# Unread products on TensorE at the seams of stages in a twelve-stage decoder kernel

## The chip, the core and the metric

The kernel runs on one core of a Trainium2 chip. The metric is the device time of one execution in microseconds, as a median over runs. The core has five engines that run their own instruction streams and meet at semaphores: TensorE (PE, matrix products into PSUM), VectorE (DVE), ScalarE (ACT), GpSimd (POOL) and SyncE (SP, which issues DMAs). PE's weight loads are shown as PEld. PE's clock has two levels, 1.2 and 2.4 GHz, shown in the profile as a granted clock of 0.5 and 1.

## What is computed

A post-norm decoder of four layers on x of 8 x 256 x 256 (2048 tokens, width 256) with a context of 8 x 120 x 192. Each layer has self-attention, cross-attention and a feed-forward part, and behind each of the twelve x = layernorm(x + part(x)).

```python
x = _layernorm(x + _L0_attn_ref(x, ...))       # 16 heads of 16
x = _layernorm(x + _L0_xattn_ref(x, ctx, ...)) # one head of 256
x = _layernorm(x + _L0_ffn_ref(x, ...))        # 8 experts, top 1
x = _layernorm(x + _L1_attn_ref(x, ...))       # causal, rotary
x = _layernorm(x + _L1_xattn_ref(x, ctx, ...))
x = _layernorm(x + _L1_ffn_ref(x, ...))        # 32 experts, top 4
x = _layernorm(x + _L2_attn_ref(x, ...))       # causal, latent keys
x = _layernorm(x + _L2_xattn_ref(x, ctx, ...)) # ternary weights, int8 activations
x = _layernorm(x + _L2_ffn_ref(x, ...))        # product keys, gathered experts
x = _layernorm(x + _L3_attn_ref(x, ...))       # state space layer with a norm of its own
x = _layernorm(x + _L3_xattn_ref(x, ctx, ...)) # 8 heads of 64
x = _layernorm(x + _L3_ffn_ref(x, ...))        # piecewise linear GELU
```

## The kernel before

The program keeps x transposed in SBUF (`xT`, 128 partitions x 2 x 2048 f32) and runs the stages L0a, L0x, L0f, L1a, L1x, L1f, L2a, L2x, L2f, L3a, L3x, L3f one after the other (a for self-attention, x for cross-attention, f for feed-forward). A stage is a series of `nc.Block()`s. In a block each engine has its own function, and the order within an engine is as written; at the end of a block stands a barrier of all engines, for which each engine first finishes all that it has been given. So nothing of the next block starts before the slowest engine is through.

The blocks that the change touches:

- `Norm.pe` (line 149) is PE's part of every layer norm, 13 in all: one in each stage and one of L3a's own (`L3a_own`). It goes over four chunks of 512 columns. For each it multiplies with the matrix of means twice: the mean of y (L165), and, once ScalarE has squared the differences, the variance (L173). Behind the last variance ScalarE takes Ln, Exp and Square (L192, L194, L196) and VectorE runs three steps (L214, L216, L218) that write `xT`. Then comes the barrier of the block: L235 in `norm_stage`, L691 in `attention_stage`, L1180 in `heads_stage`.
- `heads_stage` (L0a, L1a, L1x, L2a) has four blocks. L805 projects queries, keys and values, and SP lays the heads out through DRAM; the block ends when these transfers have landed. L1030 computes scores to find their maxima: PE masks (L989, L992) and multiplies (L1044), VectorE clears `MC` (L1058) and takes maxima (L1072, L1074), and PE turns them (L1052). L1096 is the attention: scores again, transposed (L1120), exponentials on ScalarE (L1152), values (L1135), VectorE normalises, SP lays the result into `ATc`. L1180 has the output projection (L1194) in `produce` and the norm.
- `attention_stage` (L0x, L3x): the block at L512 first waits for copies by GpSimd (L521, L522, `xs_ready`), computes the scores of two units (L536), and then loops over turning (L549), the next scores, values (L564) and, once per sequence, the output turn (L575). ScalarE's exponentials are L601.
- `bitnet_stage` (L2x): in one block four ternary layers (L1964), each waiting for its quantised input from VectorE (`bit_q`, L1945) and for the banks to be evacuated by ScalarE (`bit_lin`, L1985). Then the fused attention (block L2049; PE waits for `xs_ready` before L2067, then L2073, L2079, L2084), and the ternary feed-forward (block L2147: hidden layer L2167 behind `bit_q`, down layer L2176 behind `qh_ready`).

The constants `const` are f32: the identity (128 columns), the matrix of means (128), cosines (256), sines (256) and one column of epsilon.

Of the kernel before, what the change touches and what calls it, by code (L numbers as in the profile page):

```python
# [23 lines left out]
BANK = 512  # L24
# [107 lines left out]
NCH = T // CH  # L132


class Norm:
# [17 lines left out]
    def pe(self, pe, produce=None):  # L153

        s, nc, ps = self.c.sig, self.nc, self.c.psum
        for i in range(NCH + 2):
            if produce and i < NCH:
                produce(i)
            n = i - 1
            if 0 <= n < NCH:  # L160
                pe.wait_ge(s["y_ready"].sem, s["y_ready"].at(n + 1))
                if self.fed and n >= 2:
                    pe.wait_ge(s["d_ready"].sem, s["d_ready"].at(n - 1))
                for j in range(DH):
                    mm = nc.tensor.matmul(ps[:, self.banks(n)[0], :], self.c.mean, self.cols(self.y, n)[:, j, :], start=(j == 0), stop=(j == DH - 1))  # L165
                mm.then_inc(s["mean_ready"].sem, 1)
            n = i - 2
            if n >= 0:
                pe.wait_ge(s["sq_ready"].sem, s["sq_ready"].at(n + 1))
                if self.fed and n >= 2:  # L170
                    pe.wait_ge(s["x_ready"].sem, s["x_ready"].at(n - 1))
                for j in range(DH):
                    mm = nc.tensor.matmul(ps[:, self.banks(n)[1], :], self.c.mean, self.d2[:, n % 2, j, :], start=(j == 0), stop=(j == DH - 1))  # L173
                mm.then_inc(s["var_ready"].sem, 1)

    def act(self, act):
        s, nc, ps = self.c.sig, self.nc, self.c.psum
# [74 lines left out]
def attention_stage(nc, c, name):  # L252
# [55 lines left out]
    with ExitStack() as ctx:  # L308
# [174 lines left out]
        with ExitStack() as part:  # L483
# [22 lines left out]
            def loop(eng, body):  # L506

                with eng.Fori(0, B // 2 - 1) as n:
                    body(n)
                body(B // 2 - 1)  # L510

            with nc.Block() as block:  # L512
# [13 lines left out]
                def _(pe):  # L526
# [52 lines left out]
                    def body(n):  # L579
                        for h, u, v in pair_units():  # L580
                            turn(n, h, u, v)
                            nxt = later(n, v, 2)
                            if nxt:
                                scores(*nxt)
                            mix_values(n, h, u, v)
                            if u == U - 1:
                                outputs(n, h)
                    scores(0, 0, 0, 0)
                    scores(0, 1 // U, 1 % U, 1)
                    loop(pe, body)  # L590

                @block.scalar
# [143 lines left out]
def heads_stage(nc, c, name):  # L736
# [14 lines left out]
    with ExitStack() as ctx:  # L751
# [261 lines left out]
        with ExitStack() as part:  # L1013
# [16 lines left out]
            with nc.Block() as block:  # L1030
                @block.tensor
                def _(pe):
                    for i, (kind, k) in enumerate(order):
                        bank = 4 * (i % 2)
                        f = freed(i - 2)
# [52 lines left out]
        with ExitStack() as part:  # L1088
# [7 lines left out]
            with nc.Block() as block:  # L1096
# [14 lines left out]
                def _(pe):  # L1111
# [13 lines left out]
                    def values(u):  # L1125
# [4 lines left out]
                        for n, (k0, kn, q0, qn, col) in enumerate(key_pairs(x)):  # L1130
                            vt = k0 // KN
                            o0 = n * P if keys == "causal" else col
                            for h in range(4):
# [3 lines left out]
                                                      start=(n == 0 or keys != "causal"), stop=(n == 1 or keys != "causal"),  # L1137
                                                      skip_group_check=True)
                        mm.then_inc(s["av_done"].sem, 1)
                    scores(0)  # L1140
                    for u in range(NU):
                        if u + 1 < NU:
# [34 lines left out]
        with ExitStack() as part:  # L1177
            y = V[:, :, :].rearrange("p t d -> p (t d)")[:, 0:DH * T].rearrange("p (j t) -> p j t", j=DH)
            norm = Norm(nc, c, name + "_norm", y, part, fed=True)
            with nc.Block() as block:  # L1180
                @block.tensor
                def _(pe):
                    def produce(n):
# [4 lines left out]
                        for o in range(DH):  # L1188
                            for g in range(DH):
                                if mix:  # L1190
                                    src = ATc[:, g, :].rearrange("p (t s q) -> p s t q", s=B, q=16)[:, 2 * n:2 * n + 2]
                                else:
                                    src = ATc[:, g, n * CH:(n + 1) * CH]
                                mm = nc.tensor.matmul(ps[:, 4 + 2 * (n % 2) + o, :], w["wo"][:, g * D + o * P:g * D + o * P + P],  # L1194
                                                      src, start=(g == 0), stop=(g == DH - 1))
                        mm.then_inc(s["out_ready"].sem, 1)
                    norm.pe(pe, produce)

                @block.scalar
# [658 lines left out]
def bitnet_stage(nc, c, ins):  # L1858
# [9 lines left out]
    with ExitStack() as ctx:  # L1868
# [16 lines left out]
        with ExitStack() as part:  # L1885
# [5 lines left out]
            with nc.Block() as block:  # L1891
                @block.sync
                def _(sp):
                    sp.dma_start(wb[:, :], ins["L2x_w"]).then_inc(s["even_landed"].sem, 16)
                    sp.wait_ge(s["even_landed"].sem, s["even_landed"].at(16))
                    c.prefetch(sp, name)
# [51 lines left out]
        with ExitStack() as part:  # L1948
# [5 lines left out]
            with nc.Block() as block:  # L1954
                @block.tensor
                def _(pe):
# [13 lines left out]
                    pe.wait_ge(s["bit_q"].sem, s["bit_q"].at(2))  # L1970
                    pe.wait_ge(s["bit_lin"].sem, s["bit_lin"].at(1))
                    layer("txt", 2, qx, 4, CH, 0).then_inc(s["bit_mm"].sem, 1)
                    pe.wait_ge(s["bit_q"].sem, s["bit_q"].at(3))
                    pe.wait_ge(s["bit_lin"].sem, s["bit_lin"].at(2))
                    layer("img", 3, qc, 2, HC, 0).then_inc(s["bit_mm"].sem, 1)
                    pe.wait_ge(s["bit_q"].sem, s["bit_q"].at(4))
                    pe.wait_ge(s["bit_lin"].sem, s["bit_lin"].at(3))
                    layer("att0", 4, qc, 2, HC, 0)
                    layer("att1", 4, qc, 2, HC, 2).then_inc(s["bit_mm"].sem, 1)

# [56 lines left out]
        with ExitStack() as part:  # L2037
# [11 lines left out]
            with nc.Block() as block:  # L2049
# [9 lines left out]

                @block.tensor  # L2060
                def _(pe):

                    with pe.Fori(0, B // 2) as n:
                        for h in range(2):
# [74 lines left out]
        with ExitStack() as part:  # L2139
# [7 lines left out]
            with nc.Block() as block:  # L2147
# [6 lines left out]

                @block.tensor
                def _(pe):
                    pe.wait_ge(s["bit_q"].sem, s["bit_q"].at(1))
                    for n in range(NCH):
                        for f in range(FT):
                            if n or f >= 4:  # L2160
                                pe.wait_ge(s["hidden"].sem, s["hidden"].at(n * FT + f - 3))
                            for j in range(2 * DH):
                                if j < DH:
                                    rhs = qf[:, j, n * CH:(n + 1) * CH]
                                else:
                                    rhs = qa[:, j - DH, 2 * n:2 * n + 2].unsqueeze(2).broadcast_to([P, 2, SEQ])
                                mm = nc.tensor.matmul(ps[:, f % 4, :], qv["f1"][:, j * F + f * P:j * F + f * P + P], rhs,  # L2167
                                                      start=(j == 0), stop=(j == 2 * DH - 1))
                            mm.then_inc(s["hidden_pe"].sem, 1)
                    for n in range(NCH):  # L2170
                        for f in range(FT):
                            pe.wait_ge(s["qh_ready"].sem, s["qh_ready"].at(n * FT + f + 1))
# [791 lines left out]
def program(nc, ins, out):  # L2964
    c = Core()
    with ExitStack() as ctx:
# [15 lines left out]
        c.masks = viewb  # L2982
        c.before, c.ones, c.one = viewb["before"], viewb["ones"], viewb["one"]
        c.eps = view["eps"]
        c.heads = {k: nc.dram_tensor("heads_" + k, (HEADS * HD, T), F32).ap() for k in "qk"}
        c.slots_x = nc.dram_tensor("slots_x", (32 * 256 + 4 * T, D), F32).ap()
        c.slots_y = nc.dram_tensor("slots_y", (32 * 256 + P, D), F32).ap()
# [190 lines left out]
```

## Time and profile before

| | |
|---|---|
| median of 3 runs | 3611.88 us (3603.92 to 3612.37) |
| the profiled execution | 3609.49 us |
| its span, first to last instruction | 3607.3 us |
| mean granted clock of PE | 0.817 |
| busy: PE, PEld | 70%, 45% of the span |
| busy: DVE, ACT, POOL | 49%, 27%, 25% |

A busy share is the share of the span in which the engine executes. PE's ends are modelled, since matmuls are pipelined. An idle time has a releaser, the instruction whose semaphore came last; PEq and a line means PE's own sequencer at the barrier of the block at that line.

### The profile page before, as it was taken

The numbers are of one execution on the slowest core, as the hardware profiler recorded it, in microseconds if no ns is written. First come the engines' busy times: TensorE is split into PE (matmuls) and PEld (weight loads), VectorE is DVE, ScalarE is ACT, GpSimd is POOL, SyncE is SP. The second block draws the span as 40 slices with busy tenths as digits, with TensorE's granted clock in tenths as the row PEclk, the third lists the DMA queues.
The fourth block names the chain that finished last, engine by engine and source line by source line (L and its number), as shares of the span: only waits on it lengthen the run. The fifth ranks groups of instructions, "written<-read, shape, count | busy, mean of one in ns | idle before, by whom it ended". The sixth has DMA issues, their size and how long they took to land. (4 is left out here: it accounts for less than half of the span.)

```text
span 3607.3 us, 39849 instructions
## 1 busy us (share of the span) xinstructions
PE 2512.2 (70%) x13803; PEld 1629.9 (45%) x13803; DVE 1780.6 (49%) x4647; ACT 966.8 (27%) x1991; POOL 897.9 (25%) x859
## 2 busy tenths in 40 slices
PE   6787399797766527358762566777777755988665
PEld 3535288454443316224431325666666542475222
DVE  4634100456455412246546576656565364233887
ACT  0223022102303202020331233343433323233323
POOL 1100100310000240430000007777777401000332
PEclk9998599799988768677985588989898877857777
DMA  6300245140031136432010015222222100000000
GB/s 158 112 10 18 79 177 195 49 90 10 16 75 24 41 126 189 130 80 53 14 52 18 0 44 120 54 58 55 57 57 60 28 23 23 1 0 0 0 0 23
DMA packets 116663, 209.29 MB, mean 58 GB/s; under 512 B 38439, under 2 KB 67879, under 8 KB 112912
## 3 DMA queue, kind: packets, MB, share of 16 engines
q1 hardware_dynamic: 63344, 102.69, 10.5%
q0 software_dynamic: 53152, 104.45, 9.9%
q8 instruction: 96, 1.57, 0.2%
q14 instruction: 71, 0.58, 0.1%
HBM read 240.40 MB, written 49.09 MB: 80 GB/s over the span
## 5 line engine op out<-in xcount | busy, mean ns | idle before, releaser
L2668 POOL DMA_INDIRECT L2f_G<-in_L2f_table,L2f_idx x512 | 521.3, 1018 | 231.8 <-issue 155.2
L2725 PE MATMUL psum<-L2f_G,L2f_diag 128*128 128x256 f32 x1024 | 301.8, 460 | 170.0 <-ACT L2f_diag L2795 169.9
L2725 PEld LDWEIGHTS psum<-L2f_G,L2f_diag 128*128 128x128 f32 x1024 | 234.1, 234 | 235.4 <-ACT L2f_diag L2795 193.4
L2903 DVE CUSTOM_DVE_ANT_0 L2f_junk<-L2f_G,L2f_X 128x256 bf16<-128x256 f32 x512 | 183.1, 421 | 254.1 <-DMA L2f_G<-in_L2f_table,L2f_idx 254.0
L2795 ACT ACTIVATE L2f_diag<-const,L2f_actd 128x128 f32<-128x128 f32 x528 | 161.2, 387 | 24.6 <-DVE L2f_actd L2917 24.6
L1624 PE MATMUL psum<-L3f_h,weights 128*128 128x512 f32 x128 | 102.3, 952 | 72.4 <-DVE L3f_h L1673 72.4
L989 PE MATMUL psum<-constb 128*128 128x256 bf16 x512 | 82.8, 287 | 82.9 <-ACT L2a_PT L1152 24.3
L2358 POOL DMA_INDIRECT slots_x<-L1f_rows,L1f_put x64 | 61.5, 961 | 246.1 <-ACT L1f_rows L2400 227.2
L2702 PE MATMUL psum<-xT,L2f_mw 128*128 128x256 f32 x512 | 122.7, 383 | 0.0
L1468 PE MATMUL psum<-L0f_xeT,L0f_we 128*128 128x256 f32 x480 | 108.9, 386 | 0.9 <-DVE L0f_xeT L1503 0.9
L2547 POOL DMA_INDIRECT L1f_g<-slots_y,L1f_get x64 | 61.4, 959 | 187.0 <-ACTq L2542 167.8
L1481 PE MATMUL psum<-L0f_we,L0f_h 128*128 128x256 f32 x480 | 106.1, 379 | 0.0
L2702 PEld LDWEIGHTS psum<-xT,L2f_mw 128*128 128x128 f32 x512 | 97.2, 193 | 13.1 <-issue 0.2
L1152 ACT ACTIVATE L1a_PT<-psum 128x1536 f32<-128x1536 f32 x32 | 46.4, 1451 | 207.7 <-PE psum L1120 207.7
L824 PE MATMUL psum<-xT,weights 128*128 128x512 f32 x192 | 90.0, 632 | 16.0 <-PEq L235 11.0
L989 PEld LDWEIGHTS psum<-constb 128*128 128x128 bf16 x512 | 41.5, 100 | 129.9 <-ACT L2a_PT L1152 32.9
L1468 PEld LDWEIGHTS psum<-L0f_xeT,L0f_we 128*128 128x128 f32 x480 | 93.1, 194 | 14.4 <-issue 1.3
L2788 ACT ACTIVATE L2f_actd<-L2f_dots 128x9 f32<-128x9 f32 (+1 forms) x64 | 13.5, 211 | 316.0 <-DVE L2f_dots L2903 315.9
L1624 PEld LDWEIGHTS psum<-L3f_h,weights 128*128 128x128 f32 x128 | 33.5, 284 | 141.0 <-DVE L3f_h L1673 109.4
L1481 PEld LDWEIGHTS psum<-L0f_we,L0f_h 128*128 128x128 f32 x480 | 90.1, 190 | 11.7
L1495 ACT ACTIVATE L0f_h<-psum,L0f_we 128x256 f32<-128x256 f32 x120 | 50.4, 471 | 155.3 <-PE psum L1468 155.3
L2004 POOL PARTITION_ALL_REDUCE L2x_gm<-L2x_mx x4 | 1.4, 357 | 349.8 <-issue 324.1
(668 smaller groups left out, 5475.9 us busy)
## 6 DMA issues: line engine op xcount, KB each, us to landing
L1f_we<-in_L1f_w SPq DMA_DIRECT2D x32, 384.0 KB, 3.5
slots_x<-zeros POOLq DMA_DIRECT2D x16, 512.0 KB, 11.7
L1f_xe<-slots_x SPq DMA_DIRECT2D x32, 256.0 KB, 3.6
slots_y<-L1f_ye SPq DMA_DIRECT2D x32, 256.0 KB, 2.2
L2f_G<-in_L2f_table,L2f_idx POOLq DMA_INDIRECT x512, 2.7
L2x_wb<-in_L2x_w SPq DMA_DIRECT2D x1, 4096.0 KB, 12.2
L0f_xe<-slots_x SPq DMA_DIRECT2D x15, 256.0 KB, 8.9
slots_y<-L0f_ye SPq DMA_DIRECT2D x15, 256.0 KB, 9.2
```

Of the source, the lines that this page charges most:

```text
L824: mm = nc.tensor.matmul(dst, wt[rows, j * m + g * P:j * m + g * P + P], source[rows, j, bass.ds(col, n)], start=(k == 0), stop=(k == len(t ...
L989: nc.tensor.matmul(out, c.one, m.broadcast_to([P, 2, P]), start=True, stop=False, skip_group_check=True)
L1468: mm = nc.tensor.matmul(ps[:, f // 2, (f % 2) * TILE:(f % 2 + 1) * TILE], we[:, k, j * F + f * P:j * F + f * P + P], xeT[:, k, j, :], star ...
L1481: mm = nc.tensor.matmul(ps[:, 6 + k, q * D:(q + 1) * D], h[:, k, f, q * P:(q + 1) * P], we[:, k, W2 + f * D:W2 + (f + 1) * D], start=(f == ...
L1624: mm = nc.tensor.matmul(ps[:, 4 + o, :], w["w2"][:, f * D + o * P:f * D + o * P + P], h[:, f, :], start=(f == 0), stop=(f == FT - 1))
L2358: nc.gpsimd.indirect_dma_start(out=c.slots_x[:, :], out_offset=bass.IndirectOffsetOnAxis(ap=put[:, t, k:k + 1], axis=0), in_=rows[:, t, :] ...
L2547: nc.gpsimd.indirect_dma_start(out=g[:, t, k, :], out_offset=None, in_=c.slots_y[:, :], in_offset=bass.IndirectOffsetOnAxis(ap=get[:, t, k ...
L2668: nc.gpsimd.indirect_dma_start(out=G[:, h, k, :], out_offset=None, in_=ins["L2f_table"], in_offset=bass.IndirectOffsetOnAxis(ap=IDX[:, t, ...
L2702: mm = nc.tensor.matmul(ps[:, UP_BANK + i % 2, chunk(g)], wt[:, j * F + f * P:j * F + f * P + P], c.xT[:, j, chunk(k)], start=(j == 0), st ...
L2725: mm = nc.tensor.matmul(ps[:, MIX_BANK + t % 2, 0:D], diag[:, i % 2, k, :], row[:, D:2 * D], start=(h == 0 and k == 0), stop=(h == HEADS - ...
L2795: e = nc.scalar.activation(diag[:, i % 2, k, :], c.ident, ACT.Copy, scale=act_d[:, i % 2, k:k + 1])
L2903: e = V.tensor_tensor_reduce(out=junk[:, k, :], in0=row[:, 0:D], in1=X[:, t % 3, :], scale=1.0, scalar=0.0, op0=ALU.mult, op1=ALU.add, acc ...
```

## The change

A new helper issues n products of the f32 identity (128x128, stationary) with the first 512 columns of the constants, into a PSUM bank whose content nobody needs any more or that is overwritten later. Nobody reads them and no semaphore is raised by them. They are called

- at the end of PE's part of every norm (11 products, bank 3, or 1 where the norm is fed by a projection),
- at the start of the heads' score block (22 in L0a, 6 in L1a, 15 in L1x, 9 in L2a), of the heads' attention block (5), and of the heads' output block (11),
- in L0x and L3x before the first scores (5) and before the loop (7),
- in L2x between ternary layers (6 and 16), where the two waits also change their order, so that the products stand between them, and at the start of the fused attention (9), of the hidden layer (24) and before the down layer (15).

```diff
@@ Norm.pe
                     mm = nc.tensor.matmul(ps[:, self.banks(n)[1], :], self.c.mean, self.d2[:, n % 2, j, :], start=(j == 0), stop=(j == DH - 1))
                 mm.then_inc(s["var_ready"].sem, 1)
+        self.c.idle_products(self.banks(NCH - 1)[0], 11)
@@ attention_stage, block L512
+                    c.idle_products(4, 5)
                     scores(0, 0, 0, 0)
                     scores(0, 1 // U, 1 % U, 1)
+                    c.idle_products(4, 7)
                     loop(pe, body)
@@ heads_stage, block L1030
                 def _(pe):
+                    c.idle_products(7, {"L0a": 22, "L1a": 6, "L1x": 15, "L2a": 9}[name])
                     for i, (kind, k) in enumerate(order):
@@ heads_stage, block L1096
+                    c.idle_products(7, 5)
                     scores(0)
@@ heads_stage, block L1180
+                    c.idle_products(0, 11)
                     norm.pe(pe, produce)
@@ bitnet_stage, ternary layers
                     layer("txt", 2, qx, 4, CH, 0).then_inc(s["bit_mm"].sem, 1)
+                    pe.wait_ge(s["bit_lin"].sem, s["bit_lin"].at(2))
+                    c.idle_products(7, 6)
                     pe.wait_ge(s["bit_q"].sem, s["bit_q"].at(3))
-                    pe.wait_ge(s["bit_lin"].sem, s["bit_lin"].at(2))
                     layer("img", 3, qc, 2, HC, 0).then_inc(s["bit_mm"].sem, 1)
+                    pe.wait_ge(s["bit_lin"].sem, s["bit_lin"].at(3))
+                    c.idle_products(7, 16)
                     pe.wait_ge(s["bit_q"].sem, s["bit_q"].at(4))
-                    pe.wait_ge(s["bit_lin"].sem, s["bit_lin"].at(3))
                     layer("att0", 4, qc, 2, HC, 0)
@@ bitnet_stage, block L2049
                 def _(pe):
+                    c.idle_products(7, 9)
 
                     with pe.Fori(0, B // 2) as n:
@@ bitnet_stage, block L2147
                 def _(pe):
+                    c.idle_products(7, 24)
                     pe.wait_ge(s["bit_q"].sem, s["bit_q"].at(1))
...
                             mm.then_inc(s["hidden_pe"].sem, 1)
+                    c.idle_products(7, 15)
                     for n in range(NCH):
@@ program
+        def idle_products(bank, n):
+
+            for _ in range(n):
+                nc.tensor.matmul(c.psum[:, bank, :], c.ident, const[:, 0:BANK], start=True, stop=True)
+        c.idle_products = idle_products
```

## Rows read from the trace of the kernel before

**Rows 1.** The core's span and clock; from the page, PE's share and the clock in 40 slices
```profile
core 0: 3607.3 us, clock 0.817
PE 2512.2 (70%) x13803; PEld 1629.9 (45%) x13803; DVE 1780.6 (49%) x4647; ACT 966.8 (27%) x1991; POOL 897.9 (25%) x859
PEclk9998599799988768677985588989898877857777
```

**Rows 2.** Waits of PE, whole span: engine, line, releaser: us in total, times, longest
```profile
PE psum L1194 <- PEq L1096: 17.5, 3, 6.1
```

**Rows 3.** Timeline of PE, products of 512 f32 columns: start, us, operation, records
```profile
980.16 3.60 PE L1194 MATMUL psum<-L1a_ATc,weights 128*128 128x512 f32 x8
983.59 1.88 PE L165 MATMUL psum<-L1a_V,const 128*128 128x512 f32 x4
...
3385.55 3.78 PE L1624 MATMUL psum<-L3f_h,weights 128*128 128x512 f32 x4 [3.10 <-DVE L3f_h L1673]
```

**Rows 4.** Timeline of the seam from L0a's norm to L0x
```profile
231.54 1.96 PE L173 MATMUL psum<-L0a_norm_d,const 128*128 128x512 f32 x4 [1.76 <-DVE xT L218]
...
237.03 1.23 DVE L218 SCALAR_TENSOR_TENSOR xT<-L0a_V,L0a_norm_newton 128x1024 f32<-128x1024 f32 x1
...
238.92 2.07 PE L341 MATMUL psum<-xT,weights 128*128 x2 [5.43 <-PEq L1180]
```

**Rows 5.** Windows behind seams: length, busy PE, PEld, DVE, ACT, POOL; then PEclk, DMA
```profile
704.80:710.70 5.90, 5.87 (x7) 2.52 (x8) 4.13 (x1) 0.00 (x0) 5.90 (x2) 0.50 0.59 203
962.50:966.70 4.20, 4.17 (x5) 1.85 (x6) 0.00 (x0) 1.27 (x1) 0.00 (x0) 0.50 0.01 3
...
71.30:75.80 4.50, 4.50 (x38) 2.45 (x39) 3.60 (x2) 0.00 (x0) 0.00 (x0) 0.50 0.00 0
1094.30:1103.20 8.90, 6.79 (x56) 3.68 (x60) 1.71 (x3) 3.75 (x2) 0.00 (x0) 0.50 0.01 2
```

**Rows 6.** Timeline of the start of L0a's score block
```profile
71.28 1.86 PE L992 MATMUL psum<-constb 128*128 128x512 bf16 x4 [10.73 <-PEq L805]
72.16 3.47 DVE L1058 MEMSET L0a_MC<- 128x4096 f32 x1 [11.15 <-PEq L805]
73.07 2.09 PE L1044 MATMUL psum<-L0a_K,L0a_Q 32*128 32x128 f32 x32
...
75.67 9.05 DVE L1074 TENSOR_REDUCE L0a_MC<-psum 128x16 f32<-128x2048 f32 x4
```

**Rows 7.** Timeline of PE at the start of L1x's attention block
```profile
1094.22 2.08 PE L1120 MATMUL psum<-L1x_Q,L1x_K 32*120 32x256 f32 x16 [2.65 <-PEq L1030]
```

**Rows 8.** Timeline of PE at the start of L1a's output block
```profile
962.53 9.21 PE L1194 MATMUL psum<-L1a_ATc,weights 128*128 128x512 f32 x16 [6.05 <-PEq L1096]
```

**Rows 9.** Timeline of PE at the start of L3x's attention block
```profile
3123.66 1.95 PE L536 MATMUL psum<-L3x_Kc,L3x_Qc 64*128 64x120 f32 x16 [2.91 <-POOL L3x_Kc L522]
3127.28 1.10 PE L549 MATMUL psum<-const,L3x_Pr 128*120 128x128 f32 x4 [1.67 <-ACT L3x_Pr L601]
```

**Rows 10.** Timeline of PE and ACT in L2x: last ternary layers, fused attention, hidden, down
```profile
1948.03 3.36 PE L1964 MATMUL psum<-L2x_qc,L2x_qw 128*128 128x480 bf16 x8 [4.19 <-ACT L2x_Fu L1985]
1951.43 2.19 ACT L1985 ACTIVATE L2x_img<-psum,weights,L2x_osc 128x960 f32<-128x960 f32 x2 [3.54 <-PE psum L1964]
1961.35 3.38 PE L1964 MATMUL psum<-L2x_qc,L2x_qw 128*128 128x480 bf16 x8 [9.96 <-DVE L2x_qc L1945]
1968.50 0.68 PE L2067 MATMUL psum<-const,L2x_kb 128*120 128x128 f32 x2 [3.76 <-POOL L2x_kb L2057]
...
2058.36 1.04 PE L2167 MATMUL psum<-L2x_qf,L2x_qw 128*128 128x512 bf16 x2 [14.54 <-DVE L2x_dv L2207]
...
2095.75 4.89 PE L2176 MATMUL psum<-L2x_qh,L2x_qw 128*128 128x512 bf16 x12 [7.59 <-DVE L2x_qh L1945]
```

**Rows 11.** Windows of L3x's loop and of L2x's fused attention, columns as in rows 5
```profile
3151.30:3291.20 139.90, 120.27 (x581) 101.91 (x582) 44.67 (x98) 54.21 (x235) 7.85 (x10) 0.50 0.00 0
1956.90:2045.00 88.10, 50.11 (x152) 30.14 (x152) 45.34 (x119) 20.87 (x82) 7.39 (x16) 0.50 0.00 0
```

## The prediction, made before the change was run

> **What bounds the kernel now.** I first read the page's shares: TensorE (PE) is busy 70% of the span and its granted clock sits between 0.5 and 1 (mean 0.817), so no engine bounds the whole; the program is a string of short stages with a barrier after each, and each stage has its own limit [rows 1]. The mean clock of 0.817 means that (1 - 0.817) x 2 = 37% of the span, some 1320 us, ran at 1.2 GHz, the rest at 2.4 GHz. Next I read the list of waits for PE: what releases PE at a seam is its own sequencer at the barrier (PEq and the line of the block), with pauses of 5 to 11 us [rows 2, 4, 6]. Then the price of a product, then the time order of instructions at one seam of each kind, then the granted clock just behind these seams. The question at each seam is: does PE have free time there, how long, and what starts when PE is done?
>
> **The price of one product.** A product that nobody reads is a 128x128 f32 stationary times 512 f32 columns. Norm and output products have this very shape, and each is two records. Eight records took 3.60 us, four took 1.88 us, so four records, two products, cost 1.72 us and one product 0.86 us at 2.4 GHz [rows 3]. At 1.2 GHz four records took 3.78 us, so one product costs about 1.7 us [rows 3]. Behind a pause PE comes back at 1.2 GHz; in three such starts it ran dense work at that level for 4.5, 4.2 and 5.9 us [rows 5]. A train of N products behind a long pause so costs 0.86 N + 2.3 us, half of a 4.6 us slow start being lost. The diff adds 13 x 11 + 52 + 20 + 44 + 24 + 22 + 9 + 39 = 353 products, 304 us at full clock.
>
> **A barrier waits for all of PE's work.** The order matters more than the count. Products at the end of a block must be finished before the barrier opens for all engines. Products at the start of a block run after the barrier, when the pause is over, and the block's real products queue behind them.
>
> **Norm ends (13 norms, 11 products each).** The last variance pair starts at 231.54 and leaves PE free 1.72 us later, at 233.26; VectorE's last step ends at 238.26 and the next stage's PE begins at 238.92 [rows 4]. So the free time is 5.0 us and the 11 products need 9.5 us: they end at 242.9, and the barrier comes about 4.5 us later than now. This happens in all 13 norms, which end alike: 58 us. The gain: PE starts the next stage at 1.2 GHz now (in L1a busy for 5.87 of 5.90 us, half of which is 2.9) [rows 5]. Where a stage opens with PE's projections or routing I take 2 us back, between 0 and that 2.9; with 10 of 13 cases 20 us in all. In the other three (behind the L2a norm, L3a's own norm and the last) another engine works first or nothing follows. Net **+38 us**.
>
> **Before the heads' scores (22, 6, 15, 9 products).** The pause of 10.73 us in L0a lies before the barrier; PE's first record stands right behind it [rows 6]. Now VectorE is ready 4.4 us after PE starts (a memset of 3.47 us, then the first maximum at 75.67) and this hides PE's first unit [rows 6]. With the train, VectorE waits for 0.86 N + 2.3 + 2.0 (that unit, 3.95 us at 1.2 GHz, at full clock) - 4.4 = 0.86 N - 0.1 us. Over 52 products that is 44 us. The units that follow ran slow before in part; I give back 1.5 us a stage (bounds 0 and 2.3, a slow start's half), 6 us. Net **+38 us**.
>
> **Before the heads' attention (5 products, four stages).** Each train costs 0.86 x 5 + 2.3 = 6.6 us behind the barrier; ScalarE and VectorE wait for scores. What it returns: in L1x PE ran 8.9 us at 1.2 GHz with 6.79 us busy [rows 5, 7], half of which, 3.4 us, is the most; ScalarE's exponentials pace part of it, so 2.8. Net 3.8 x 4 = **+15 us**.
>
> **Before the output projections (11 products, four stages).** In L1a the barrier opens and PE starts at once at 962.53; the idle 6.05 us is before the barrier [rows 8]. A train costs 11.8 us and returns 2.1 us (4.17 us busy at 1.2 GHz, [rows 5]). Net 4 x 9.7 = **+39 us**.
>
> **L0x and L3x attention (5 and 7 products).** In L3x PE waits 2.91 us for GpSimd's copies, of which the barrier itself takes 0.7 (238.26 to 238.92, rows 4) and 2.2 lie behind it, then 1.67 us for ScalarE between the two trains [rows 9]. 4.3 - 2.2 plus 6.0 - 1.7 is 6.4 us; both stages, with a microsecond returned, **+12 us**.
>
> **L2x.** Six products stand behind the wait for the evacuation of the layer before, which was the last thing waited for (4.19 us, released by ScalarE): 5.2 + 2.3 - 1.5 (the layer's 3.36 us at full clock) = +6. Sixteen stand before the last layers: PE then waits for VectorE's quantised input, 9.96 us in all, of which 2.2 us go by before ScalarE's evacuation of 2.19 us ends: 13.8 + 1 - 7.7 - 1.7 = +5. Nine in front of the fused attention: of PE's 3.76 us of idle time some 2.2 go to such an evacuation and 0.7 to the barrier, so I let 1 us be free: 7.7 - 1 + 0.3, a part of a slow start, = +7. Twenty-four in front of the hidden layer: 22.9 against the 14.54 us less some 2 that lie before the barrier opens, less 2 returned = +8. Fifteen in front of the down layer: 12.9 against 7.59 = 5.3, of which about 2 vanish since VectorE fills four buffers ahead = +3 [rows 10]. Sum **+29 us**.
>
> **The sum.** 38 + 38 + 15 + 39 + 12 + 29 = 171 us. The profiled execution took 3609.5 us (2.4 us under the median of the runs), so 3609.5 + 171 = 3780 us, 4.7% slower. Bounds: if the full clock returns nothing, 20 + 6 + 11 + 8 + 1 + 7 = 53 us more, 3833 us; if every return is twice what I take, 3727 us.
>
> **Rivals.** (1) *Half price.* A product costs 0.43 us, one record, perhaps because it loads the same weights again. Then 11 products are 4.7 us and fit the norms' 5.0 us, so the norms give 20 us back; the trains behind barriers still cost: by the same formulas, with 4.6 us at 0.86 us each first, scores +16, attention +6, outputs +19, L0x and L3x +2, L2x +3. Sum +26, 3636 us. For it: each count times 0.43 is close to the pause it stands at (22 is 9.5 of 10.7 us, 11 is 4.7 of 5.4). Against it: the measured price, from the same shape with a constant stationary operand [rows 3]. 6%.
> (2) *L3x keeps the full clock.* Its loop runs nearly all at 1.2 GHz although PE is busy 120.27 of 139.90 us [rows 11]. If the 12 products carry it in at 2.4 GHz and it stays, half of PE's time goes, at most 60 us: 3720 us. Against: the stage was granted full clock for a moment and lost it again. 9%.
> (3) *Not slower: the clock never falls again.* If leaving each seam at full clock keeps PE there through the stages, the three long slow stretches L3x, L2x's attention (50.11 of 88.10 us busy, [rows 11]) and the rest pay. It decides where PE's busy time at 1.2 GHz shrinks by 342 us, half of which is the 171 us; L3x and L2x's attention together hold 170, so the dips inside L2f, L3a and L3f must go as well, which hold no added product. At that point 3610 us, and down to about 3560 us. 3%. The Trainium skill (TensorE: Matmul & The Clock Gate, section "Why this matters for your kernels") asks for no long idle gaps between bursts of matmuls; by that rule the change is right in kind, and its time would be this rival's. The trace agrees at the seams, where a fall follows each pause, and not inside L3x [rows 5, 11].
> (4) *The change does nothing*, because products whose result nobody reads are dropped on the way: 3612 us. Nothing in the trace speaks for it. 2%.
>
> **Chances and range.** The forecast has 80%. Its own spread is 3727 to 3833. Rivals 1, 3 and 4 (11%) lie below 3700 and are left out; rival 2 is in. Range 3700 to 3830. A measurement of this kernel can tell about 0.3% from no change. Slower by more than that: forecast and rivals 1 and 2, 95%; within: rival 4, 2%; faster: rival 3, 3%.
>
> **What would show it.** The page should have some 706 more PE records of a new line, 0.43 us apart at full clock. At a norm's end PE, not VectorE, should be the last to finish, with the next stage 9.5 rather than 5.0 us behind the last variance product. In the scores stage of L0a VectorE's first maximum should come some 23 us behind the barrier and not 4.4. The mean clock should rise a little, to about 0.84, while the span grows. Wrong would be: single records, a seam that keeps its length, or the L3x loop at clock 1.

## The result, and the profile after

The changed kernel took 3782.61 us (median of 8 runs, 3776.37 to 3795.73) against 3614.79 us for the kernel before beside it: a ratio of 1.0468, 95% interval 1.0450 to 1.0486. That is 169 us slower; 171 were forecast, as 3780 us. Where microseconds stand beside a ratio, here and below, they are the ratio's difference from 1 times 3613 us. A train is the run of added products at one place.

The profiled execution took 3791.26 us. First come the core's span and clock, then lines of the page: the engines' shares, the clock in 40 slices, and the group of the added products (line L3000: records, busy us, mean ns, idle time before them).

```profile
core 0: 3789.0 us, clock 0.846
...
PE 2782.4 (73%) x14509; PEld 1742.5 (46%) x14509; DVE 1779.1 (47%) x4647; ACT 965.8 (25%) x1991; POOL 900.8 (24%) x859
...
PEclk9999599899998768768996698988889887957868
...
L3000 PE MATMUL psum<-const 128*128 128x512 f32 x706 | 342.4, 645 | 84.9 <-PEq L808 38.5
```

Against [rows 1] PE has 706 more records, so no product is dropped on the way. The clock rose from 0.817 to 0.846, while the span grew by 181.7 us. PE's busy time grew by 270.2 us, but the products are 342.4 of it: by these modelled ends all other products became 72 us cheaper. So the clock did return something; it cost more than it returned.

The seam from L0a's norm to L0x, timeline of PE and VectorE (start, us, engine, line, operation, records):

```profile
262.80 1.96 PE L173 MATMUL psum<-L0a_norm_d,const 128*128 128x512 f32 x4 [1.76 <-DVE xT L219]
264.59 9.60 PE L3000 MATMUL psum<-const 128*128 128x512 f32 x22
...
268.29 1.23 DVE L219 SCALAR_TENSOR_TENSOR xT<-L0a_V,L0a_norm_newton 128x1024 f32<-128x1024 f32 x1
...
274.84 1.55 PE L342 MATMUL psum<-xT,weights 128*128 x3 [0.65 <-PEq L1185]
```

VectorE is done at 269.52 and L0x starts at 274.84, 0.65 us behind the last product. From the last variance pair to the next stage it was 7.38 us [rows 4] and is 12.04.

The windows of that train and of the start of L0x, and two in L3x's attention block; columns as in [rows 5]:

```profile
265.00:274.70 9.70, 9.19 (x22) 3.80 (x20) 3.40 (x4) 1.74 (x3) 0.00 (x0) 1.00 0.00 0
274.80:281.00 6.20, 6.16 (x15) 2.82 (x16) 0.00 (x0) 1.99 (x3) 0.00 (x0) 1.00 0.11 27
...
3306.50:3319.00 12.50, 10.05 (x84) 7.75 (x82) 6.44 (x15) 5.59 (x28) 1.57 (x2) 1.00 0.01 1
3325.80:3465.80 140.00, 120.39 (x583) 102.09 (x582) 44.70 (x98) 54.09 (x235) 7.85 (x10) 0.50 0.00 0
```

L0x now opens at granted clock 1.00, as meant. L3x's loop begins at 1.00 and then runs 140 us at 0.50, as in the kernel before [rows 11].

Trains behind a barrier or a wait, timeline of PE and DVE: L0a's scores, L1a's scores, L1a's output block, L2a's scores, L2x's last layers.

```profile
71.94 21.32 PE L3000 MATMUL psum<-const 128*128 128x512 f32 x44 [10.92 <-PEq L808]
72.82 3.47 DVE L1062 MEMSET L0a_MC<- 128x4096 f32 x1 [11.34 <-PEq L808]
93.09 1.03 PE L995 MATMUL psum<-constb 128*128 128x512 bf16 x4
95.37 4.49 DVE L1078 TENSOR_REDUCE L0a_MC<-psum 128x16 f32<-128x2048 f32 x2 [19.07 <-PE psum L1048]
...
824.39 6.83 PE L3000 MATMUL psum<-const 128*128 128x512 f32 x12 [3.50 <-PEq L808]
...
1009.19 12.58 PE L3000 MATMUL psum<-const 128*128 128x512 f32 x22 [5.58 <-PEq L1100]
...
1768.41 10.14 PE L3000 MATMUL psum<-const 128*128 128x512 f32 x18 [15.13 <-PEq L808]
...
2075.61 7.11 PE L3000 MATMUL psum<-const 128*128 128x512 f32 x12 [4.10 <-ACT L2x_Fu L1993]
2086.62 15.70 PE L3000 MATMUL psum<-const 128*128 128x512 f32 x32 [2.28 <-ACT L2x_img L1993]
2102.16 1.78 PE L1970 MATMUL psum<-L2x_qc,L2x_qw 128*128 128x480 bf16 x8
```

The pause in front of L0a's scores is still 10.92 us (10.73 in [rows 6]): the train didn't fill it, it was put behind it. The first maximum comes 23.4 us after PE starts instead of 4.4, and VectorE's 19.07 us of idle time is released by PE. The last ternary layer costs 1.78 us, not 3.38 [rows 10]; the 16 products in front of it take 15.70.

The two profiled executions compared by stage and block, each from its first instruction to that of the next, in us:

| part | forecast | before to after |
|---|---|---|
| 13 norm ends | +58 | +4.66 at the seam above; 4.3 to 4.7 each, +57.9 in all (57.8 in norms_only) |
| return in the stages behind norms | -20 | -2.1 L0x, -4.1 L0f, -3.1 L1a, -0.9 L1x, -4.2 L1f, -1.7 L2a, -0.3 L2f, 0 L3a, -2.0 L3x, -1.6 L3f: -20 |
| heads' scores | +38 | +18.5, +0.4, +14.6, +6.9: +40.4 |
| heads' attention | +15 | +4.3, +2.3, +5.3, +5.4: +17.3 |
| output projections | +39 | +56.2 with the norm end in the block, less 4 x 4.7: +37.5 |
| L0x, L3x attention | +12 | +7.8, +0.7: +8.5 |
| L2x layers, fused, feed-forward | +11, +7, +11 | +11.6, +6.9, +11.5: +30 |
| sum | +171 | +172 |

The two spans differ by 181.7 us, 10 more. Of these 7.5 are L1f's experts, 156.7 to 164.2 us, whose time lay between 147.7 and 165.5 in the twelve profiles of this study, in no order with the edits. The median of the runs, +169, is the better figure for the whole.

### The profile page after: what moved, and what is told of

Same layout as the page of the kernel before. It is cut to its first block and busy times, and to the rows that moved or that the text cites. A ratio compares the mean times of both kernels' runs of the same rounds, so it can differ in the third digit from the quotient of the medians.

```text
span 3789.0 us, 41259 instructions
## 1 busy us (share of the span) xinstructions
PE 2782.4 (73%) x14509; PEld 1742.5 (46%) x14509; DVE 1779.1 (47%) x4647; ACT 965.8 (25%) x1991; POOL 900.8 (24%) x859
## 3 DMA queue, kind: packets, MB, share of 16 engines
q8 instruction: 102, 1.67, 0.2%
## 5 line engine op out<-in xcount | busy, mean ns | idle before, releaser
L3000 PE MATMUL psum<-const 128*128 128x512 f32 x706 | 342.4, 645 | 84.9 <-PEq L808 38.5
L3000 PEld LDWEIGHTS psum<-const 128*128 128x128 f32 x706 | 144.7, 208 | 271.2 <-issue 263.6
L1487 PEld LDWEIGHTS psum<-L0f_we,L0f_h 128*128 128x128 f32 x480 | 90.2, 190 | 11.6
```

What stands on the lines that cost most here:

```text
L1487: mm = nc.tensor.matmul(ps[:, 6 + k, q * D:(q + 1) * D], h[:, k, f, q * P:(q + 1) * P], we[:, k, W2 + f * D:W2 + (f + 1) * D], start=(f == ...
L3000: nc.tensor.matmul(c.psum[:, bank, :], c.ident, const[:, 0:BANK], start=True, stop=True)
```

## Experiments

The computation is whole in all of them: only products that nobody reads are added, and two waits in L2x change their order. That swap stays in every edit but l3x_loop. It costs nothing that can be seen: in heads_only it stands in L2x without any product, and the block of the ternary layers took 44.23 us against 44.22.

**norms_only**: the helper is called at the end of the norms and nowhere else. Diff against the kernel after, cut:

```diff
-                    c.idle_products(4, 5)
-                    c.idle_products(4, 7)
-                    c.idle_products(7, {"L0a": 22, "L1a": 6, "L1x": 15, "L2a": 9}[name])
...
         self.c.idle_products(self.banks(NCH - 1)[0], 11)
```

> Only the 11 products at the end of each of the 13 norms; none of the others. Theory (the train of 9.5 us outlasts the 5.0 us that the norm's tail leaves to PE, and the barrier waits for it): 13 x 4.5 = 58 us, less 20 us that the full clock returns in the next stages = +38 us over the kernel before, 3653 us. Rival (the barrier does not wait for the products, only the next block's PE work queues behind them): stages that open with another engine would lose nothing, 10 x 4.5 - 20 = +25 us. Rival (half price): 20 us faster.

Measured: 3646.95 us, ratio 1.0105 (1.0069 to 1.0141), +38 us (25 to 51). In the trace the 13 norm ends grew by 57.8 us, and the first blocks of the stages behind them gave back 21. The first rival, that the barrier doesn't wait for the products, would give +25 us, at the edge of the interval; the trace rules it out, since the seams behind L2a's norm and behind L3a's own, where VectorE works first, grew by 4.7 and 4.3 us as well. The term stands with both its halves.

**heads_only**: the calls of the heads' score, attention and output blocks alone, where the change puts them. Diff against the kernel after, cut:

```diff
-        self.c.idle_products(self.banks(NCH - 1)[0], 11)
-                    c.idle_products(4, 5)
...
                     c.idle_products(7, {"L0a": 22, "L1a": 6, "L1x": 15, "L2a": 9}[name])
```

> Only the trains at the start of the three blocks of the four heads stages (22, 6, 15, 9; 5; 11 products). Theory: they start when the pause is over and are added to the path almost whole: 38 + 15 + 39 = +92 us, 3707 us. From the trace of the changed kernel, where L1a's scores grew by 0.4 us and not by 4, I would now say 85. Rival (the parts only cost this much together, since each finds the clock at a different level alone): off by over 15 us.

Measured: 3705.44 us, ratio 1.0259 (1.0221 to 1.0296), +94 us. The interval (80 to 107 us) holds both the forecast's 92 and the 85 to which I had lowered it, for a reason that did not hold: L1a's scores grew by 2.8 us here and by 0.4 in the changed kernel. Scores, attention and outputs grew by 42.8, 18.2 and 36.8 us in the profile, against 40.4, 17.3 and 37.5 there, so the trains cost nearly the same alone.

**heads_moved**: the same 116 products, ahead of the three barriers instead of behind them. Diff against heads_only:

```diff
@@ heads_stage, end of the projections
+                    c.idle_products(7, {"L0a": 22, "L1a": 6, "L1x": 15, "L2a": 9}[name])
@@ start of the scores
-                    c.idle_products(7, {"L0a": 22, "L1a": 6, "L1x": 15, "L2a": 9}[name])
@@ end of the scores
+                    c.idle_products(0, 5)
@@ start of the attention
-                    c.idle_products(7, 5)
@@ end of the attention
+                    c.idle_products(7, 11)
@@ start of the output projection
-                    c.idle_products(0, 11)
```

> The same 116 products as in the run with the heads' trains alone, each train moved to the end of PE's function in the block before, so ahead of the barrier and inside the pause (bank 7, 0 and 7). Theory (place, not count, decides): scores' trains outlast their pauses by 8.9, 2.3, 5.8 and 2.8 us, attention's by 2.3 us each, outputs' by 4.5 us each: 20 + 9 + 18 = 47 us, less the 25 us that the full clock returns = +22 us, some 70 us less than with the trains behind the barrier. Rival (what counts is only how much PE has to do): the same +92 us.

Measured: 3641.55 us, ratio 1.0080 (1.0052 to 1.0108), +29 us. Timeline around the start of L0a's scores, and the train at the end of that block:

```profile
61.06 19.05 PE L2992 MATMUL psum<-const 128*128 128x512 f32 x44
...
80.41 1.02 PE L993 MATMUL psum<-constb 128*128 128x512 bf16 x4 [0.30 <-PEq L805]
81.29 3.47 DVE L1060 MEMSET L0a_MC<- 128x4096 f32 x1 [19.60 <-PEq L805]
...
131.28 4.46 PE L2992 MATMUL psum<-const 128*128 128x512 f32 x10
```

The train now lies in the time in which SP's transfers run. It needs 19 us for a pause of 10.7, so VectorE starts at 81.29 and not 72.16, 9 us later; with the train behind the barrier its first maximum was 19 us later. PE leaves the train without a fall of the clock: its first mask row takes 1.02 us, not 1.86 [rows 6]. Place alone is worth 94 - 29 = 65 us for the same products. The 7 us above the expectation of 22 are spread. By stage, the five products at the end of the scores and what they return gave +2.8, +0.9, +4.1, +1.9, and the eleven at the end of the attention +1.2 to +2.7 each, against -1.8 to -2.6 in each output block.

**rest_only**: the calls in L0x, L3x and L2x alone, with the two swapped waits. Diff against the kernel after:

```diff
-        self.c.idle_products(self.banks(NCH - 1)[0], 11)
-                    c.idle_products(7, {"L0a": 22, "L1a": 6, "L1x": 15, "L2a": 9}[name])
-                    c.idle_products(7, 5)
-                    c.idle_products(0, 11)
```

> Only the trains in L0x and L3x (5 and 7) and in L2x (6, 16, 9, 24, 15), and the two swapped waits. Theory: 12 + 29 = +41 us, 3656 us. The sum of the three parts should be the whole, 38 + 92 + 41 = 171 against 168 measured. Rival (the swapped waits cost something too): more than 41 with L2x's ternary layers over 13 us longer.

Measured: 3650.09 us, ratio 1.0098 (1.0059 to 1.0136), +35 us against 41 expected. L2x's ternary layers grew by 12.4 us, under the 13 of the rival, and the swap alone was free in heads_only. The three parts give 38 + 94 + 35 = 167 us, the whole 169: within their intervals the terms add.

**norms_five**: norms_only with a count that fits the pause.

```diff
-        self.c.idle_products(self.banks(NCH - 1)[0], 11)
+        self.c.idle_products(self.banks(NCH - 1)[0], 5)
```

> Only the norms' trains, with 5 products instead of 11. Theory: 5 x 0.86 = 4.3 us fit into the 5.0 us of the tail, so nothing is added and the return stays (the starts of L0x, L0f, L1a, L1x, L1f, L2a, L3x and L3f shortened by 1.6 to 3.3 us with 11 products): -18 us against the kernel before, and 13 x 4.5 = 58 us less than with 11. Rival (the clock needs the whole 9.5 us train, or falls in the rest of the pause): 0. Rival (products in the tail slow VectorE and ScalarE down): slower than before.

Measured: 3594.84 us, ratio 0.9957 (0.9943 to 0.9972), -15.5 us. The same seam, PE and VectorE:

```profile
232.13 1.96 PE L173 MATMUL psum<-L0a_norm_d,const 128*128 128x512 f32 x4 [1.77 <-DVE xT L219]
233.92 4.46 PE L2990 MATMUL psum<-const 128*128 128x512 f32 x10
237.62 1.23 DVE L219 SCALAR_TENSOR_TENSOR xT<-L0a_V,L0a_norm_newton 128x1024 f32<-128x1024 f32 x1
239.52 10.99 PE L342 MATMUL psum<-xT,weights 128*128 x25 [1.14 <-PEq L1181]
```

PE is done at 238.38, VectorE at 238.85: the barrier is VectorE's again, 7.39 us behind the variance pair (7.38 before), and L0x's projections still take 32.77 us instead of 34.85. The 13 seams together are 0.5 us longer than before, so the products in the tail don't slow VectorE either. Six products fewer at each norm turn +38 us into -15.5 us. Here the whole of a train's cost is hidden and only its return is left.

**bf16_same**: the change with all its counts and places, in bf16 products.

```diff
-                nc.tensor.matmul(c.psum[:, bank, :], c.ident, const[:, 0:BANK], start=True, stop=True)
+                nc.tensor.matmul(c.psum[:, bank, :], c.one, constb[:, 256:768], start=True, stop=True)
```

> The whole change, same places and counts, but each product with bf16 operands (identity and 512 columns of the bf16 constants). Theory (the cost is the product's own duration): four records of the bf16 hidden layer are 0.86 us apart, so a product is 0.22 us instead of 0.86 at full clock and 0.43 at 1.2 GHz. 353 products are 76 us instead of 304; norms: 2.4 us, all hidden; trains of the heads stages 2.4 to 7 us behind the barrier. Sum about 0, between -15 and +15 us of the kernel before. Rival (barrier order or the clock makes the cost, not the duration): over +100 us.

Measured: 3621.23 us, ratio 1.0035 (1.0015 to 1.0055), +12.6 us. L0a's train and VectorE's first maximum:

```profile
70.70 7.08 PE L3000 MATMUL psum<-constb 128*128 128x512 bf16 x21 [10.52 <-PEq L808]
...
79.89 11.41 DVE L1078 TENSOR_REDUCE L0a_MC<-psum 128x16 f32<-128x2048 f32 x5 [5.21 <-PE psum L1048]
```

The train takes 7.1 us instead of 21.2 (one of its 22 records is missing in the trace). The first products start 0.43 us apart, at 1.2 GHz; behind 75.40 they stand 0.22 us apart. At a quarter of the price the change loses 0.35% instead of 4.7%: it is the products' own duration that costs, not a stall that their presence causes. The result lies inside the expected -15 to +15 us. It is still no gain, since the trains behind the barriers cost more than they return: attention and output trains together +5.7, +5.9, +7.4, +4.9 us, of which the rest of the output block gave back some 2 each.

**fitted**: f32 products, the heads' trains ahead of the barrier that they are meant to bridge, and all counts cut to the pause. Diff against the kernel after:

```diff
@@ Norm.pe
-        self.c.idle_products(self.banks(NCH - 1)[0], 11)
+        self.c.idle_products(self.banks(NCH - 1)[0], 5)
@@ attention_stage
-                    c.idle_products(4, 5)
+                    c.idle_products(4, 2)
-                    c.idle_products(4, 7)
@@ heads_stage, end of the projections
+                    c.idle_products(7, {"L0a": 11, "L1a": 3, "L1x": 8, "L2a": 5}[name])
@@ start of the scores
-                    c.idle_products(7, {"L0a": 22, "L1a": 6, "L1x": 15, "L2a": 9}[name])
@@ end of the scores
+                    c.idle_products(0, 2)
@@ start of the attention
-                    c.idle_products(7, 5)
@@ end of the attention
+                    c.idle_products(7, 5)
@@ start of the output projection
-                    c.idle_products(0, 11)
@@ bitnet_stage
-                    c.idle_products(7, 6)
-                    c.idle_products(7, 16)
+                    c.idle_products(7, 8)
-                    c.idle_products(7, 9)
-                    c.idle_products(7, 24)
+                    c.idle_products(7, 14)
-                    c.idle_products(7, 15)
+                    c.idle_products(7, 8)
```

> f32 products again, but counts cut to the free time and trains ahead of the barrier in the heads stages: norms 5; heads 11, 3, 8, 5 at the end of the projections, 2 at the end of the scores, 5 at the end of the attention; L0x and L3x 2 before the first scores; L2x 8 before the last layers, 14 and 8 in the feed-forward part. Theory: nothing is added, and the returns are norms 18, heads some 12, L2x some 4: -34 us, 3580 us, the best of all kernels. Rival (the time of PE is on the path so rarely that a faster start is given back, as in L2a where the projections end earlier and the wait for the heads' transfers grows from 5.6 to 15.1 us): -15 us or less.

Measured: 3576.67 us, ratio 0.9915 (0.9898 to 0.9932), -31 us. L0a, PE and DVE:

```profile
60.58 9.61 PE L2997 MATMUL psum<-const 128*128 128x512 f32 x22
72.67 1.42 PE L995 MATMUL psum<-constb 128*128 128x512 bf16 x4 [2.49 <-PEq L807]
...
77.06 11.41 DVE L1078 TENSOR_REDUCE L0a_MC<-psum 128x16 f32<-128x2048 f32 x5
```

Now the train is inside the pause and the first maximum follows the memset as before. PE still idles 2.49 us and is at 1.2 GHz half a microsecond later, so L0a's scores give nothing (52.8 us against 52.2). The gain beyond norms_five is in the attention blocks (-0.9 to -2.1 us each against the kernel before, where norms_five has +0.9 to -0.9) and in the output blocks (-2.1 to -2.6 each, where norms_five has 0 to -0.8). L2x's ternary layers are 1.7 us shorter too, but they are 2.3 us shorter in heads_moved, which adds no product there, so that is not shown to come from the train.

**l3x_loop**: the kernel before, with four bf16 products in each of the 32 units of L3x's loop, about rival 2.

```diff
                             mix_values(n, h, u, v)
+                            if name == "L3x":
+                                for _ in range(4):
+                                    nc.tensor.matmul(ps[:, 4, 256:512], c.one, c.spare, start=True, stop=True, skip_group_check=True)
...
+        c.spare = constb[:, 384:640]
```

> The kernel before with four bf16 products of 256 columns in each of the 32 units of L3x's loop and no product anywhere else. Tells whether the long slow stretch of L3x (165 us at 1.2 GHz) is a matter of what PE does inside the loop. If the clock then stays up: the units of 3.9 us shrink to about 3.1, the loop to 130 us, -30 us over all. If it does not: the added 4 x 0.21 us per unit stand on PE, which bounds the loop, +27 us. With the seams' trains alone the loop fell back after some 12 us, so I take the second for likelier, 6 to 4.

Measured: 3606.01 us, ratio 0.9990 (0.9976 to 1.0004): not told from no change, and neither of the two expected times, -30 and +27 us. PE in the loop, from the timeline (L588 are the added products):

```profile
3200.11 1.97 PE L564 MATMUL psum<-L3x_V,L3x_PT 120*128 x8
3201.87 1.06 PE L588 MATMUL psum<-constb 128*128 128x256 bf16 x4
...
3204.86 1.34 PE L564 MATMUL psum<-L3x_V,L3x_PT 120*128 x8
3206.04 0.60 PE L588 MATMUL psum<-constb 128*128 128x256 bf16 x4
```

The loop goes back and forth between the levels: here it rises in the middle of a unit. At 1.2 GHz a unit takes 4.75 us, 0.85 more than without the products. At full clock it takes 2.7 to 3.3 us, less than the 3.9 us of the kernel before at 1.2 GHz.

**fitted_loop4 and fitted_loop8**: fitted with four and with eight such products a unit. Diff of the second against fitted (the first has 4):

```diff
+                            if name == "L3x":
+                                for _ in range(8):
+                                    nc.tensor.matmul(ps[:, 4, 256:512], c.one, c.spare, start=True, stop=True, skip_group_check=True)
```

> The fitted trains and the four bf16 products of 256 columns per unit of L3x's loop together. The fitted kernel's L3x attention took 157 us in its trace against 165 before, the loop products alone 152. Theory (the loop's clock is what both act on, and more full-clock time can be had): L3x attention 140 to 150 us, 10 us under the fitted kernel, 3567 us. Rival (both reach the same state, no more): 3577 us like the fitted kernel.

> The same with eight per unit. If more dense work keeps the clock up for good: units of about 2.5 + 0.86 = 3.4 us, attention block 140 us. If the clock falls now and then as with four, each slow unit pays 8 x 0.21 = 1.7 us: attention block 160 to 170 us, 3580 to 3590 us. I take the second for likelier.

Measured: 3567.90 us, ratio 0.9872 (0.9848 to 0.9896), and 3566.59 us, ratio 0.9870 (0.9847 to 0.9892): -46 and -47 us, not told from each other. Both are some 15 us below fitted's -31, with intervals that just do not overlap (0.9896 and 0.9892 against 0.9898). Windows over L3x's loop, from its first turn to its end, in this order: before, bf16_same, l3x_loop, fitted, fitted_loop4, fitted_loop8 (columns as in [rows 5]).

```profile
3127.30:3287.20 159.90, 137.30 (x689) 118.08 (x689) 52.86 (x116) 64.08 (x289) 9.42 (x12) 0.51 0.00 0
```
```profile
3141.30:3287.40 146.10, 119.96 (x689) 102.51 (x688) 52.86 (x116) 62.84 (x285) 9.42 (x12) 0.61 0.00 0
```
```profile
3137.00:3283.50 146.50, 119.58 (x817) 100.29 (x817) 52.86 (x116) 62.86 (x289) 9.42 (x12) 0.78 0.00 1
```
```profile
3099.40:3250.80 151.40, 126.41 (x688) 108.42 (x686) 52.86 (x116) 63.42 (x287) 9.42 (x12) 0.57 0.00 0
```
```profile
3104.00:3248.90 144.90, 117.00 (x815) 97.90 (x814) 52.89 (x116) 62.31 (x286) 9.44 (x12) 0.79 0.00 1
```
```profile
3101.90:3238.50 136.60, 112.79 (x943) 95.14 (x941) 52.87 (x116) 62.28 (x286) 9.44 (x12) 0.94 0.00 1
```

In fitted_loop8 PE is busy for less time with more products: 943 records take 112.79 us, 689 took 137.30, because the clock is 0.94 and not 0.51. Four products a unit show no such thing by themselves: l3x_loop's loop took 146.50 us, and bf16_same's, with none inside, 146.10. A unit of fitted_loop8, from values to values:

```profile
3119.48 1.10 PE L565 MATMUL psum<-L3x_V,L3x_PT 120*128 x8 [1.85 <-ACT L3x_PT L619]
3120.42 1.04 PE L589 MATMUL psum<-constb 128*128 128x256 bf16 x8
3121.30 0.60 PE L550 MATMUL psum<-const,L3x_Pr 128*120 128x128 f32 x4
3121.83 0.71 PE L537 MATMUL psum<-L3x_Kc,L3x_Qc 64*128 64x120 f32 x8
3122.59 1.10 PE L565 MATMUL psum<-L3x_V,L3x_PT 120*128 x8
```

That is 3.11 us with 0.88 us of added products in it, against 3.9 us without any at 1.2 GHz. For four products the expectation held (3567 us; the block took 150.3 us in the profile). For eight, the one that I called likelier failed: the block took 142.0 us, close to the 140 of the other case. The whole kernel is none the faster for it than with four, so how much of the block's 8 us between the two (150.3 and 142.0) is steady stays open.

## Why the prediction was right, and where it was not

**The mechanism held.** A product costs 0.86 us as read from [rows 3]: 22 records in 9.60 us are eleven. Behind a barrier a train costs 0.86 N + 2.3: for 22 that is 21.2 us, and PE went from train to mask in 93.09 - 71.94 = 21.15 us. Ahead of a barrier it costs what sticks out of the pause, 4.5 us forecast, 4.3 to 4.7 measured. The signs for the page came as told: 706 more records, PE and not VectorE last at a norm's end, a first maximum some 23 us behind L0a's barrier, a mean clock near 0.84.

**Norms, attention, outputs, L2x** are within 2.3 us of their terms. That norm ends and returns are two separate things is shown by norms_only (+38) and norms_five (-15.5). The return of 20 us is right as a sum and not stage by stage: 2 us each, 2.9 at most, were forecast; L0f, L1a and L1f gave back 4.1, 3.1 and 4.2, L1x 0.9, and L2f and L3a next to nothing. That these came out at 20 together is in part luck.

**Heads' scores**: the sum held, 40.4 against 38, but not its division. For L1a the formula gives 0.86 x 6 - 0.1 - 1.5 = 3.6 us and the stage grew by 0.4 (2.8 in heads_only). The step that failed is the return of 1.5 us for every stage alike, 2.3 at most. The start of this block in windows (columns as in [rows 5]), before and after:

```profile
779.00:792.70 13.70, 11.21 (x84) 5.93 (x84) 9.64 (x9) 0.00 (x0) 0.00 (x0) 0.50 0.01 2
```
```profile
823.90:827.30 3.40, 2.91 (x4) 1.39 (x5) 2.03 (x1) 0.00 (x0) 0.00 (x0) 0.50 0.02 5
827.30:841.00 13.70, 12.34 (x129) 6.57 (x128) 9.79 (x11) 0.00 (x0) 0.00 (x0) 1.00 0.00 1
```

In the kernel before it ran at 1.2 GHz for 13.7 us, after the change only for the first 3.4 us, so the train returned more than the slow start's half that I had set as its bound. L0a's and L1x's terms, 17.3 and 11.3 by the formula, were 1.2 and 3.3 us too low in exchange. That the sum came out right is luck as well.

**L0x and L3x**: 8.5 against 12. L0x is over its 6 (7.8), L3x far below it (0.7). Two terms are mis-sized. L3x's pauses were taken for both stages, but in L0x of the kernel before PE waits 2.02 us for GpSimd's copies and not 2.91, and not at all between the first scores and the loop, where 1.67 us were counted as free: there the seven products stand on the path whole. And the return in L3x is larger than the microsecond taken for both. The timeline of L3x after:

```profile
3295.90 4.53 PE L3000 MATMUL psum<-const 128*128 128x512 f32 x10 [1.05 <-PEq L331]
3300.36 1.25 PE L537 MATMUL psum<-L3x_Kc,L3x_Qc 64*128 64x120 f32 x16
3301.54 6.28 PE L3000 MATMUL psum<-const 128*128 128x512 f32 x14
3307.65 0.60 PE L550 MATMUL psum<-const,L3x_Pr 128*120 128x128 f32 x4
...
3309.97 0.60 PE L550 MATMUL psum<-const,L3x_Pr 128*120 128x128 f32 x4
...
3319.52 1.97 PE L576 MATMUL psum<-const,L3x_A 128*128 128x128 f32 x8 [1.67 <-DVE L3x_A L674]
...
3324.41 1.10 PE L565 MATMUL psum<-L3x_V,L3x_PT 120*128 x8 [1.37 <-ACT L3x_PT L617]
```

The trains brought PE into the loop at full clock. The loop's first unit takes 2.32 us from turn to turn (3307.65 to 3309.97) instead of 3.9, and full clock lasts until 3319, through a handful of units. Then come waits of 1.67 us for VectorE and 1.37 us for ScalarE, and from 3325.8 the clock is 0.50. So some 5 us came back, where one was taken for both stages together.

**The rivals.** Half price fell: there are two records a product, 0.43 us apart. "L3x keeps the full clock" fell for this change: 165.1 us before, 165.8 after. Products ahead of the loop carry full clock into a handful of units. Only with eight products inside each unit was the clock up for most of the block, 23 us shorter in one profile; that is less than half of the 60 us that the rival allowed. "The clock never falls again" fell: the time at 1.2 GHz went from 1320 to (1 - 0.846) x 2 x 3789 = 1167 us, only 153 less. The trace after shows the seams bridged, with L0x at 1.00, and not the long loop. The Trainium skill (TensorE: Matmul & The Clock Gate, section "Why this matters for your kernels") asks for no long idle gaps between bursts of matmuls. The runs here agree where the filling fits into the pause: norms_five and fitted gain 0.4% and 0.9% by it. Where it doesn't fit or stands behind the barrier, it costs more than it returns, 4.7% in the changed kernel.

**What stays open.** L3x's attention block took 165.1, 165.8, 165.2, 165.3, 165.0 and 163.4 us in six profiles without products in its loop (before, after, heads_only, heads_moved, norms_five, rest_only) and 156.1, 156.8 and 152.0 in the other three (norms_only, fitted, bf16_same). No edit orders them. In the three short ones the clock rose to 1.00 for some units late in the loop without any product there. So fitted's 8 us may be chance, and so may the 13 and 15 us of l3x_loop and fitted_loop4 (151.7 and 150.3 us); only fitted_loop8's 142.0 us lies clear of what the loop did without products. The ratios rest on 4 to 12 runs of each edited kernel and not on these single profiles. Why the clock rises at one place in the loop and not at another is not shown.

## What to carry to other kernels

Price a filling product by its own duration (0.86 us for 512 columns in f32, 0.22 in bf16, at full clock) and cut the train to the pause, which ends where the slowest other engine ends: eleven products in a pause of five cost 4.5 us a seam, and five cost nothing. Put it ahead of the barrier, in the block whose end PE waits for; as the first thing behind a barrier it fills nothing and is paid in full, with the slow start on top. What is left then is the clock's return: up to 4 us a seam, and 0.9% in this kernel.

## What was not expected of the hardware

L3x's loop, in which PE was busy 86% of the time (120.27 of 139.90 us, [rows 11]), stayed at 1.2 GHz there, and it ran at 0.78, 0.79 and 0.94 of full clock in one profile each when four, four and eight products of 256 bf16 columns were added to each unit. With eight the added work paid for itself in its block: 165.1 us became 142.0. With four the block took 151.7 and 150.3 us, as short as bf16_same's 152.0 without any inside, so there the gain rests on fitted_loop4's ratio against fitted's. I had expected such products in l3x_loop either to keep the clock up throughout or to cost their duration; the clock goes up and down within one block instead.

The clock also fell over a short pause. In fitted, 9.61 us of dense products at full clock were followed by 2.49 us of idle time, and the first scores of L0a ran slow: 2.09 us for 32 records, as in [rows 6], where the pause had been 10.73 us. In the changed kernel, behind its train, they took 1.17 us.
